# Graph attention with layer norm: query projection of map 2 in the direct form, score weights in natural order through a staging tile

## The edit

Map 2 is projected directly, as maps 0 and 1 are (`PROJECTED` 2 to 3). It takes its values in the 256-column form, in the first slot of stage 1, and the products of map 3 move from the last slots of the start and the first two of stage 1 into slots 1 to 4 of stage 1. For the riding maps the turned queries are stored in the order (k, a) within a 32-block. The weights' side is loaded into a new tile `q_stage`, and one ScalarE copy moves it into `queries` in natural order; the moving side is still loaded directly. The exponential's input and output are viewed in runs of 32 instead of every eighth float. The number of DMAs per map and their bytes stay as they were. Rounding x moves from k == 3 to k == 2.

```diff
-    PROJECTED = 2
+    PROJECTED = 3
-    QUERY_READS = 6
+    QUERY_READS = 3
-        q_turned = sb("q_turned", [P, SQ, NB])
+        q_turned = sb("q_turned", [P, NB, SQ])
+        q_stage = sb("q_stage", [REP, N], F32R)
...
-                for r, side, part in ((0, 0, 0), (0, 1, 0), (2 * D, 1, 0), (D, 0, 0), (D, 1, 1), (2 * D, 0, 1)):
-                    sp.dma_start(queries[r:r + D, b % 2, side, :].rearrange("p (j f) -> p j f", j=QUADS).bitcast(F32),
+                if b > PROJECTED:
+                    sp.wait_ge(q_arranged, b - PROJECTED)
+                for r, part in ((0, 0), (D, 0), (2 * D, 1)):
+                    sp.dma_start(q_stage[r:r + D, :].rearrange("p (j f) -> p j f", j=QUADS).bitcast(F32),
+                                 q_shuffle[b % 2, :, :, part, :].rearrange("j p f -> p j f")).then_inc(stage_loaded, 16)
+                for r, part in ((0, 0), (D, 1), (2 * D, 0)):
+                    sp.dma_start(queries[r:r + D, b % 2, 1, :].rearrange("p (j f) -> p j f", j=QUADS).bitcast(F32),
                                  q_shuffle[b % 2, :, :, part, :].rearrange("j p f -> p j f")
                                  ).then_inc(queries_loaded[b % 2], 16)
...
+            def arrange_queries(b):
+
+                act.wait_ge(stage_loaded, 16 * QUERY_READS * (b - PROJECTED + 1))
+                act.copy(queries[:, b % 2, 0, :].rearrange("p (k q a) -> p k q a", k=NB, q=QUADS),
+                         q_stage[:, :].rearrange("p (q k a) -> p k q a", k=NB, q=QUADS)).then_inc(q_arranged, 1)
...
-                    to = to.rearrange("p (k n) -> p k n", k=NB)
-                    score = score.rearrange("p (n k) -> p k n", k=NB)
+                    to = to.rearrange("p (k q a) -> p k q a", k=NB, q=QUADS)
+                    score = score.rearrange("p (q k a) -> p k q a", k=NB, q=QUADS)
...
                 for k in range(NB):
                     exponent(s + 1, k)
+                    if k == (7 if s == 1 else 6) and s + 2 < B:
+                        arrange_queries(s + 2)
                     if s == 1 and k == 0:
-                        copy_pair(3, 2)
-                    if s == 1 and k == 1:
-                        copy_pair(3, 3)
+                        copy_vt(2, 0)
+                        copy_vt(2, 1)
+                    if s == 1 and 1 <= k <= PAIRS:
+                        copy_pair(3, k - 1)
...
-                        if k == 3:
+                        if k == 2:
                             round_x(s + 3)
...
-                dve.transpose(q_turned[:, :, :].rearrange("p a k -> p k a"), vt[:, b % 3, :, 2 * C:WW]).then_inc(q_turn_done, 1)
+                dve.transpose(q_turned[:, :, :], vt[:, b % 3, :, 2 * C:WW]).then_inc(q_turn_done, 1)
...
                 if t == 14:
-                    turn_queries(2)
+                    split_q(2, 0)
+                    split_q(2, 1)
...
-                    if k == (2 if s == 1 else 1) and s + 2 < B:
+                    if k == (5 if s == 1 else 1) and s + 2 < B:
                         turn_queries(s + 2)
...
                 if k == 0 and b >= PROJECTED:
+                    pe.wait_ge(q_arranged, b - PROJECTED + 1)
                     pe.wait_ge(queries_loaded[b % 2], 16 * QUERY_READS * ((b - PROJECTED) // 2 + 1))
...
                 rows = q_side(b, 0)[:, k * P:(k + 1) * P]
-                if b >= PROJECTED:
-
-                    rows = q_side(b, 0).rearrange("p (n k) -> p n k", k=NB)[:, :, k]
...
-                if t >= 10 and t <= 13:
-                    values_adj_queries(2, t - 10)
+                if t == 13:
+                    project(2)
...
-                if t >= 14:
-                    values_adj_queries(3, t - 14)
...
                     scores(s + 1, k)
+                    if s == 1 and k == 0:
+                        values_and_adj(2, 0)
                     attend(s, k)
-                    if s == 1 and k < 2:
-                        values_adj_queries(3, k + 2)
+                    if s == 1 and k == 0:
+                        values_and_adj(2, 1)
+                    if s == 1 and 1 <= k <= PAIRS:
+                        values_adj_queries(3, k - 1)
```

More of the change, by code:

```diff
@@ L153, in attention_kernel @@
         queries_saved = sem("queries_saved")
+        stage_loaded = sem("stage_loaded")
+        q_arranged = sem("q_arranged")
         queries_loaded = [sem(f"queries_loaded{i}") for i in range(2)]
@@ L260, in save_queries @@
                     sp.wait_ge(queries_loaded[b % 2], 16 * QUERY_READS * ((b - PROJECTED) // 2))
+                    sp.wait_ge(stage_loaded, 16 * QUERY_READS * (b - PROJECTED - 1))
                 sp.dma_start(q_shuffle[b % 2].rearrange("j p h f -> (j p) (h f)"),
@@ L283, in _ @@
                 sp.dma_start(x_sb[:, b, :], x[b]).then_inc(x_loaded[b], 16)
-            save_queries(PROJECTED)
-            load_queries(PROJECTED)
             for b in range(LAST):
@@ L290, in _ @@
                     load_next(b - 1)
-                if b + 3 < B:
+                if b >= 1 and b + 3 < B:
                     save_queries(b + 3)
@@ L294, in _ @@
                     load_shuffled(b)
+                if b == 0:
+                    save_queries(PROJECTED)
                 if b + 3 < B:
@@ L373, in _ @@
                 if k == 4:
+                    add_bias(1, 0)
+                if k == 6:
                     split_x(2)
-                    add_bias(1, 0)
                 if k == 7:
@@ L378, in _ @@
                     split_x(3)
-                    add_bias(2, 0)
                     scale_values(1, 0)
-                    add_bias(2, 1)
                     scale_values(1, 1)
@@ L384, in _ @@
                 scale_values(s, 2)
-                if s + 2 < B:
+                if s == 1:
+                    add_bias(2, 0)
+                    add_bias(2, 1)
+                elif s + 2 < B:
                     add_bias(s + 2, 0)
@@ L388, in _ @@
                     split_x(s + 3)
+                if s == 1:
+                    add_bias(3, 0)
                 if s >= 2:
@@ L503, in _ @@
                     copy_vt(1, 0)
-                if t == 9:
+                if t == 10:
                     copy_vt(1, 1)
-                if t >= 10 and t <= 13:
-                    copy_pair(2, t - 10)
                 if t == 11:
                     round_x(3)
-                if t >= 14:
-                    copy_pair(3, t - 14)
+                if t == 12:
+                    round_q(2)
             act.wait_ge(bn_chain, 7)
@@ L564, in turn_queries @@
                 dve.wait_ge(q_turn_done, done)
-                whole = q_turned[:, :, :].rearrange("p a k -> p (a k)")
+                whole = q_turned[:, :, :].rearrange("p k a -> p (k a)")
                 dve.tensor_copy(q_parts[:, 0, :], whole).then_inc(q_hi_done, 1)
```

## The computation

```python
# per map: x is 128 channels x 1024 points; wq 32 x 128; adj 128 x 128
x_q = einsum('dc,bcn->bnd', wq, x)
x_k = einsum('dc,bcn->bdn', wq, x)
attn = softmax(x_q @ x_k, axis=-1)                      # 1024 x 1024
attn = attn / (1e-9 + attn.sum(axis=1, keepdims=True))
x_v = einsum('dc,bcn->bdn', adj, x) + bv
x_r = einsum('bdn,bnm->bdm', x_v, attn)
t = einsum('dc,bcn->bdn', adj, x - x_r) + bt            # then batch norm with given mean, var
g = x + relu(t * gamma + beta)
out = layernorm(x + g, axis=-1)                         # over the 1024 points
```

## The kernel as it stood

| what | value |
|---|---|
| time, median of 3 runs | 396.96 us (395.99 to 397.5) |
| the profiled execution | 396.32 us |
| its span, slowest core (all cores) | 394.5 us (391.3 to 394.5) |
| busy share of the span: PE, PEld, DVE, ACT, POOL | 94%, 92%, 73%, 58%, 40% |
| stretch 120 to 145 us, of 25 us: PE, DVE, ACT busy | 25.00, 19.38, 15.36 us, granted clock 1.00 |
| stretch 50 to 60 us: PE busy, granted clock | 2.88 us, 0.69 |
| stretch 60 to 70 us: PE busy, granted clock | 10.00 us, 0.79 |
| score weight load, maps 0 and 1 (20 to 50 us) | 190 ns mean |
| score weight load, 120 to 345 us | 329 ns mean |
| rounding of x on ScalarE, 128x1024 (120 to 345 us) | 1033 ns mean |
| PE waiting for the DMA of queries | 7.1 us, once |

### One profiled run, no edit

How to read it: one execution, slowest core, us unless ns; L and a number is a source line. 1 busy time by engine, 2 the same in 40 slices (tenths; PEclk the granted TensorE clock), 3 DMA queues, 4 the chain that set the end, 5 groups by cost and what they waited for, 6 DMA issues and landing times.

```text
span 394.5 us, 8310 instructions; the slowest of 8 cores (391.3 to 394.5 us)
## 1 busy us (share of the span) xinstructions
PE 372.2 (94%) x2747; PEld 361.0 (92%) x2747; DVE 286.2 (73%) x568; ACT 229.5 (58%) x365; POOL 159.1 (40%) x141
## 2 busy tenths in 40 slices
PE   7799929999999999999999999999999999999992
PEld 5688829999999999999999999999999999999991
DVE  3775733678777868778787868777787778887755
ACT  5587723566656566566757566566747566455411
POOL 1444501442615454442625454342635454231341
PEclk9699977999999999999999999999999999999998
DMA  6300050627264464627354454717354472522112
GB/s 164 114 3 0 2 159 2 146 70 188 80 189 105 171 126 160 161 90 183 105 185 88 184 134 162 160 68 202 107 170 99 167 156 106 149 107 69 56 53 107
DMA packets 29562, 46.79 MB, mean 119 GB/s; under 512 B 3536, under 2 KB 21584, under 8 KB 29520
## 3 DMA queue, kind: packets, MB, share of 16 engines
q1 hardware_dynamic: 29376, 46.01, 41.1%
q10 hardware_dynamic: 144, 0.26, 0.2%
HBM read 26.86 MB, written 19.40 MB: 117 GB/s over the span
## 4 chain that ended last, share of the span: by engine, by line
PE 87%; DVE 5%; issue 3%; DMA 2%; ACT 1%; SPq 1%; DVEq 0%; POOLq 0%; POOL 0%; ACTq 0%
PE att_ps L864 55%; PE score_ps L823 18%; PE turn_ps L853 4%; PE turn_ps L855 4%; PE turn_ps L854 4%; DVE neg_max L573 1%; DMA queries<-q_shuffle 1%; PE score_ps L806 1%; DVE pre L626 1%; PE turn_ps L838 1%; SPq L269 1%; DMA q_shuffle<-q_parts 1%; PE turn_ps L840 1%; PE turn_ps L839 1%; DVE y_sb L658 0%
## 5 line engine op out<-in xcount | busy, mean ns | idle before, releaser
L864 PEld LDWEIGHTS att_ps<-values,probs 128*128 128x128 f32 x2048 | 250.5, 192 | 5.9 <-issue 0.2
L864 PE MATMUL att_ps<-values,probs 128*128 128x129 f32 x2048 | 250.7, 275 | 0.0
L452 ACT ACTIVATE probs<-score_ps,neg_max 128x1024 f32<-128x1024 f32 x128 | 142.6, 1114 | 133.2 <-DVE neg_max L573 133.1
L573 DVE TENSOR_REDUCE neg_max<-score_ps 128x1 f32<-128x1024 f32 x128 | 155.3, 1214 | 51.4 <-PE score_ps L823 51.3
L823 PE MATMUL score_ps<-queries 96*128 96x512 f32 x256 | 101.7, 480 | 9.7 <-DMA queries<-q_shuffle 7.1
L823 PEld LDWEIGHTS score_ps<-queries 96*128 96x128 f32 x256 | 68.5, 314 | 10.7 <-issue 10.4
L321 POOL TENSOR_TENSOR x_lo<-x_sb,x_hi 128x1024 fp32r<-128x1024 f32 x15 | 35.4, 2362 | 100.5 <-ACT x_hi L415 100.5
L351 POOL TENSOR_TENSOR y_sb<-y_sb,x_sb 128x1024 f32<-128x1024 f32 x15 | 35.8, 2389 | 56.9 <-ACT y_sb L462 56.4
L344 POOL TENSOR_TENSOR values<-vt,values 128x256 f32<-128x256 f32 (+1 forms) x45 | 34.2, 760 | 33.7 <-DVE values L607 33.7
L328 POOL TENSOR_TENSOR vt<-vt,value_bias 128x512 f32<-128x512 f32 x32 | 40.7, 1272 | 8.0 <-ACT vt L427 8.0
L626 DVE SCALAR_TENSOR_TENSOR pre<-att_ps,col_inv,vt 128x128 f32<-128x128 f32 x128 | 37.6, 345 | 6.5 <-DVE col_inv L617 3.0
(11 more groups left out here) (81 smaller groups left out, 181.1 us busy)
## 6 DMA issues: line engine op xcount, KB each, us to landing
queries<-q_shuffle SPq DMA_DIRECT2D x84, 128.0 KB, 4.5
x_sb<-x SPq DMA_DIRECT2D x15, 512.0 KB, 4.1
out<-y_sb SPq DMA_DIRECT2D x15, 512.0 KB, 2.6
shuffle<-squares SPq DMA_DIRECT2D x14, 512.0 KB, 2.9
shuffled<-shuffle SPq DMA_DIRECT2D x56, 128.0 KB, 4.0
q_shuffle<-q_parts SPq DMA_DIRECT2D x14, 256.0 KB, 2.2
x_sb<-x SPq DMA_DIRECT2D x2, 256.0 KB, 3.2
out<-y_sb SPq DMA_DIRECT2D x1, 256.0 KB, 2.1
```

The costliest lines, as they stand in the source:

```text
L452: act.activation(to, score, ACT.Exp, bias=neg_max[:, p, k:k + 1], accum_out=row_sum[:, p, k:k + 1]).then_inc(exp_done, 1)
L573: dve.tensor_reduce(neg_max[:, b % 2, k:k + 1], score_ps[:, k % 2, :], AX.X, ALU.max, negate=True).then_inc(max_done, 1)
L864: done = pe.matmul(att_ps[:, (b * NO + g) % 2, at:at + VW], probs[:, b % 2, i, j * P:(j + 1) * P], values[:, b % 2, i, :], start=(i == 0 a ...
```

## Timing with the edit

The kernel now needs 3.7% less time.

The changed kernel takes 382.12 us (380.2 to 383.8, 4 runs) where the kernel before takes 396.94 us. The ratio is 0.9626, 95% interval 0.9596 to 0.9656, so the change takes 3.7% off.

A forecast was written before the change was run, and what follows sets the result against it. The prediction took TensorE to bound the middle of the kernel. Its terms, 18.5 us from contiguous weights less VectorE waits and 2.4 us at the start, made about 21 us: 397 becomes 376 us, range 370 to 384 us.

The forecast's parts named there:

- TensorE bounds the middle and pays for strided weights: Middle of the kernel: TensorE busy without a gap at full clock; strided score pairs take 0.69 or 0.60 us, contiguous 0.47 us.
- The size of that term, 1.4 us a map or 19.6 us: Score pairs of maps 2 to 15: contiguous weights save 4 x 0.22 + 4 x 0.13 us per map, over 14 maps.
- The 1.1 us taken off because VectorE would be waited for: First half of each map: VectorE works almost without a pause and may be waited for, 1.1 us off the gain.
- The start, a gain of 2.4 us: Start of the kernel: map 2 no longer goes through memory; 9.8 us go, 7.4 us of new costs come.
- 9.8 us of waiting and half clock: Before and behind map 2's first scores: 7.12 us of waiting and 2.7 us lost at half clock go.
- The projection, put at 1.1 us: Start of the kernel: projecting map 2 directly costs TensorE 1.1 us.
- The wait for map 3: Start, after map 2's sixth scores: TensorE waits 3.3 us for map 3's query parts, plus 0.7 us for a lower clock.
- the 2.3 us of waits for map 2: Start of the kernel: TensorE waits about 2.3 us for map 2's rounding and splits.
- The added ScalarE copy falls where there is room: ScalarE's new copy, estimated at 1.03 us, falls where ScalarE still has room.

## Review

### Why the prediction was right, and where it was not

Forecast were 376 us and faster, out of 397 us; measured were 382.1 us, within the range of 370 to 384 us. The sign and the main cause were right, and the gain was forecast 6 us too large.

The main cause is the layout of the score weights, with one condition. With weights read every eighth float put back into the changed kernel, and nothing else, it took 395.6 us instead of 382.1 us. Contiguous weights alone in the old kernel gave only 391.3 us; together with the rounding of x one slot earlier, 383.9 us. The condition is a line of the change that the prediction did not weigh: with the rounding of x put back alone, the changed kernel took 392.1 us, outside the forecast range. That the time fell inside it is in part luck.

- **That TensorE bounds the middle and pays for strided weights: right.** The weight load fell from a median of 319 to 190 ns. A score pair (two products of 512 columns, each with its own load) so loads 0.26 us faster, and starts its successor 0.13 to 0.14 us earlier: about half of the difference shows. The Trainium skill, Advanced Engine Details and Errata, section SBUF Cachelines, has lines of 16 bytes and a penalty where each access goes to another line; by that rule the old step of 32 bytes pays and a contiguous block does not, and the trace agrees, with 319 against 190 ns.
- **The size of that term, 1.4 us a map or 19.6 us: the step that failed most.** It put four pairs at 0.22 us, which is 0.69 less 0.47 us. But 0.69 us was a pair behind attention products and 0.47 us one behind projection products; the place behind attention costs 0.08 us whatever the layout. Contiguous pairs there take 0.55 us, so the saving is 0.14 us, 4 x 0.14 + 4 x 0.13 = 1.08 us a map, and 14 x 1.08 = 15.1 us. That is 4.5 us less than forecast. A stage (the work from one map's second block to the next map's) fell by 1.07 us with the whole change, and by 1.02 us by the weights alone; in the time they are worth 13.5 us.
- **The 1.1 us taken off because VectorE would be waited for: wrong.** No such wait came. The engine chain with no slack was another one: ScalarE rounds x, GpSimd splits it in 2.36 us, TensorE projects it. In the old kernel the split ended 0.15 us before the products, the same distance as where they waited for it, and in three of 11 stages they did wait, by 0.3 us. With contiguous weights alone TensorE waited for it 12 times, 7.3 us in all. The changed kernel escapes it because it rounds x one slot earlier; moved alone in the old kernel, that rounding gave 1.2 us. The 1.1 us taken off brought the sum nearer to the measured time, but for a wait that did not exist.
- **The start, a gain of 2.4 us: wrong, mainly in one term.** That 9.8 us of waiting and half clock go was sound: the wait of 7.12 us is gone, and with it 2.5 us behind it (a slot of 5.66 us, where 3.16 us is usual). Two waits of 0.7 us for copies of map 2's products went too, which the prediction had not counted. The projection, put at 1.1 us, took 1.5 us (six products between 41.08 and 42.59 us). The wait for map 3 was forecast at 3.3 us and 0.7 us for the clock, though the prediction's own numbers, 3.3 us late plus 9.0 us of way less 9.4 us of work, give 2.9 us. It was 2.52 us, and the slot behind it (score pair, attention and projection products) took 4.55 instead of about 3.03 us, so 1.5 us for the clock. That the sum of 4.0 us held is luck: the two errors cancel. The failed term is the 2.3 us of waits for map 2: they were 0.93 us for the split and 3.15 us for a copy that stood in ScalarE's queue behind an exponential, which in turn waited for VectorE's row maximum. With that copy ahead of the exponential the kernel took 376.3 us, 5.8 us less; what goes beyond the 3.15 us, about 2.6 us, is put down to the half clock behind the wait: the granted clock from 50 to 60 us was 0.72 as built and 1.00 with the copy moved. As built, the trace shows 97.92 us from the first scores to the second block of map 4, against 98.92 us before; the faster weights of maps 2 and 3 are worth about 2 us of that, so the new start itself costs about 1 us in place of gaining 2.4. The medians of the eight cores, 96.2 against 97.3 us, say the same.
- **The added ScalarE copy falls where there is room: right from map 4 on.** It takes 1.04 us (forecast 1.03 us), and no wait of TensorE for it shows there. The wait for map 3 ended with the last load on seven cores and with this copy on one (2.73 us). Its cost apart from the rest was not measured.

In sum, the weights gave 13.5 us with the rest in place, and everything else together 0.3%, as much as the earlier rounding alone gave in the old kernel (395.6 and 395.8 us). Once the weights are fast, the rest is worth more. A kernel with contiguous weights and earlier rounding, but the old start and the old way of the queries, took 383.9 us, about 2 us more than the changed one (ratios to the kernel before 0.9681 and 0.9626, their intervals just overlapping). In the traces it is 1.1 us faster from the first scores to the second block of map 4 and 1.3 us slower in the 11 stages behind, on the slowest cores; by the medians of the eight it is 0.8 us faster and 1.9 us slower. So the new start costs about 1 us, and the new way of the queries, runs of 32 and copy, gains 1.3 to 2 us. How that gain divides among its parts is open.

### What to carry to other kernels

Price a change of operand layout by pairs of rows in the same place: the same neighbour ahead, the same size, only the layout different. When the bounding engine gets faster, list what ends just before its next work starts; a chain that had no slack left took more than half of the expected gain in one experiment here (5.7 us came instead of 15), and one line that starts it earlier gave it back. Measure slack against a row that did wait: the 0.15 us between the split and its reader looked like slack, but stood there where the reader waited too. When a round trip over memory is replaced by work in place, walk the in-order queue of each helper engine through it: one copy behind one exponential cost 5.8 us, where the transfer had cost some 9.6 us.

### What the runs showed of the hardware

- A weight load of 128 floats in 96 rows takes 190 ns when they lie together and 319 ns at a step of eight floats (medians); of the 0.26 us by which the two loads of a score pair of 512-column fp32r products differ, 0.13 to 0.14 us shows in the distance to the next product.
- A score pair costs 0.55 us behind attention products and 0.47 us behind projection products with the same contiguous weights. What makes the 0.08 us was not looked into.
- A wait of TensorE of 3.15 us was followed by about 6 us at a granted clock of 0.50, the 1.2 GHz level, with products at about half their pace (256-column products every 0.21 us, against 0.12 us), and after one of 2.52 us a slot took 4.55 instead of 3.03 us. After waits of 0.93 us nothing of the kind shows. The length of the wait alone does not settle it: on another core, in the kernel with the copy moved ahead, a wait of 2.55 us was followed by a slot of 3.13 us at a granted clock of 1.00.
- The turning of the queries on VectorE, 128x256 in 32x32 blocks, fell from a median of 0.634 to 0.446 us when its output was written in contiguous runs of 32.
